# Self-attention and channel filter on one core: the transposition of g moved from TensorE to VectorE's 32x32 blocks and a trip through DRAM

## The chip, the cores and the metric

The kernel runs on one core of one Trainium2 chip. The metric is device time in microseconds (us) of one launch. TensorE multiplies, VectorE and ScalarE move and transform data between PSUM and SBUF, GpSimd works on SBUF alone, SyncE issues nearly all DMAs.

## The reference

Sixteen images of 256 channels and 32x32 pixels, all fp32. Per image:

```python
theta = einsum('bchw,kc->bkhw', x, theta_w)          # 32 rows x 1024 pixels
phi   = pool2(einsum('bchw,kc->bkhw', x, phi_w))     # 32 rows x 256
g     = pool2(einsum('bchw,kc->bkhw', x, g_w))       # 128 rows x 256
beta  = softmax(theta^T phi, axis=-1)                # 1024 x 256
o_in  = g @ beta^T                                   # 128 x 1024
y     = gamma * einsum('bchw,kc->bkhw', o_in, o_w) + x
out   = y + einsum('fc,bchw->bfhw', tpl, y)          # a band of 27 channels, circular
```

The sum over m in `o_in` has to lie on the partitions, so the kernel needs g with m on the partitions: two tiles of 128x128 per image, `gT`, each as a rounded high part and a low part (fp32r), since every product here is made of three fp32r products.

## The kernel before

One block of code per engine, ordered by hand with semaphores. `image(i, par)` is one of the 16 images: pair i, buffer par. Images (0,0) and (0,1) are written out apart; the other 14 are called "mixed" (their channel halves are summed first, `sum_x`). The pipeline is two images deep: while TensorE does the attention of image n, it also projects and scores image n+1, and theta and phi of n+2 are begun.

TensorE's order for a steady image n is `scores_transposed` of n (two halves, L1159), `g_projection` of n+1 h 0, `filter_x` of n, `g_projection` h 1 (L1067 to L1069 serve all of these), `attention_input_high` of n h 0 (L1214, the first reader of `gT_hi` and `gT_lo`), `filter_x`, `scores` of n+1 h 0 (L1143, psX), `attention_input_low` (L1221), `scores` h 1 (psZ), the rest of the attention, `filter_x`, `theta_phi` of n+2 (L1091), **`g_transposed` of n+1 (L1123)**, and the last `add_high_attention` and `add_low_attention` (L1237, L1242).

`g_transposed` is two fp32 transpositions by `ident` into PSUM. ScalarE's `gT_high` (L630) rounds them into `gT_hi`, and VectorE's `gT_low` (L817) subtracts into `gT_lo`; `filter_x` of h 0, f 0 waits for `gT_lo` in order to write the same bank again.

VectorE's order in a steady image n is `gT_low` of n, `theta_low` of n+1 h 0, `pool_phi` twice, `phi_copy`, `pool_g` h 0, `split_phi` (L806), `pool_g` h 1 (L782), `theta_low` h 1 (L789), `maxima` h 0 (L859), `o_in_low`, `maxima` h 1, `o_in_high` and `o_in_low` h 1, `out_of_psum`, then `shifts`, `turn_shifts` (L891, four 32x32 transpositions), `spread_shifts` twice (L899), `out_of_psum`.

GpSimd's order is `sum_x` of n+2 h 0 (L530), `prob_low` of n twice (L488), `sum_x` h 1, `x_low` of n+2 twice (L481).

SyncE's order is the load of x of n+2 in two halves (L333), the store of image n-1 (L392), the edge rows of n+1 in six DMAs (`x_edges`, L359).

Of the kernel before, what the change touches and what calls it, by code (L numbers as in the profile page):

```python
# [33 lines left out]
P = 128  # L34


def attention_then_channel_filter(nc, x, proj_wT, o_w, gamma, ring, out):
# [23 lines left out]
    with ExitStack() as ctx:  # L61
# [42 lines left out]
        phi_aug = sb("phi_aug", [P, 2, M], F32R)  # L104
        phi0_pool = sb("phi0_pool", [K, M])
        g_pool = sb("g_pool", [P, M])
        gT_hi = sb("gT_hi", [P, MT, CG], F32R)
        gT_lo = sb("gT_lo", [P, MT, CG], F32R)
        o_in_hi = sb("o_in_hi", [P, 2, HALF], F32R)
# [92 lines left out]
        g_done = sem("g_done")  # L202
        g_pooled = sem("g_pooled")
        gT_done = sem("gT_done")
        gT_hi_ready = sem("gT_hi_ready")
        gT_lo_ready = sem("gT_lo_ready")
        o_in_done = sem("o_in_done")
# [24 lines left out]

        def diagonal(tile):
            return bass.AP(tensor=tile, offset=0, ap=[[CT * C, P], [C + P, CT], [1, P]])

        block = ctx.enter_context(nc.Block())

# [61 lines left out]
        def gT_bank(i, par):  # L299
            if is_first(i, par):  # L300
                return g_out_ps[:, 0:M]
            if is_last(i, par):
                return tp_g_o_in_ps[:, 0:M]
            return turn_ps[0][:, 0:M]

        def o_in_bank(i, par, h):
# [22 lines left out]
        @block.sync  # L329
        def _(sp):  # L330
            def load_half(i, par, h):
                cols = slice(h * HALF, (h + 1) * HALF)
                sp.dma_start(x_raw[:, par, :, cols], x_v[2 * i + par][:, :, cols]).then_inc(x_loaded[h][par], 16)  # L333

            def load(i, par):
                for h in range(2):
                    load_half(i, par, h)

            for h in range(2):
                for t in range(CT):  # L340
                    cols = slice(h * HALF, (h + 1) * HALF)
                    sp.dma_start(x_raw[:, 0, t, cols], x_v[0][:, t, cols]).then_inc(x0_loaded[h][t], 16)
            load_half(0, 1, 0)
            load_half(0, 1, 1)
            for t in range(CT):
                diagonals = bass.AP(tensor=ring.tensor, offset=t * P, ap=[[1, P], [1, C]])
                sp.dma_start(band_rev[:, t, :], diagonals).then_inc(band_loaded, 16)
            sp.dma_start(o_sb[:], o_w.rearrange("(t p) k -> p t k", p=P)).then_inc(o_loaded, 16)
            for row in range(0, K_EDGE, REACH):
                corners = bass.AP(tensor=ring.tensor, offset=(P - REACH) * (row // REACH % 2), ap=[[1, REACH], [C, CT], [1, P]])  # L350
                sp.dma_start(edge_raw[row:row + REACH], corners).then_inc(edge_w_loaded, 16)
            sp.dma_start(gamma_sb[:], gamma.partition_broadcast(P)).then_inc(gamma_loaded, 16)

            def stack_edges(dst, loaded, parts, first=0):

                for n, part in enumerate(parts, first):
                    for e, rows in enumerate((slice(0, REACH), slice(P - REACH, P))):
                        row = (2 * n + e) * REACH
                        sp.dma_start(dst[row:row + REACH].bitcast(F32), part[rows].bitcast(F32)).then_inc(loaded, 16)  # L359

            def x_edges(i, par):
                for h in range(2):
                    sp.wait_ge(x_lo_ready[h], from_second(1, i, par, 1))
                if is_mixed(i):
                    stack_edges(x_edge[:, par, 0], x_edge_loaded[par], (x_hi[:, par, 0], x_hi[:, par, 0], x_lo[:, par, 0]))
                else:
                    stack_edges(x_edge[:, par], x_edge_loaded[par], (x_hi[:, par], x_hi[:, par], x_lo[:, par]))

            def image0():
                for h in range(2):  # L370
                    for t in range(CT):
                        sp.wait_ge(x0_hi_ready[h][t], 1)
                stack_edges(x_edge[:, 0], x_edge_loaded[0], (x_hi[:, 0], x_hi[:, 0]))
                for h in range(2):
                    for t in range(CT):
                        sp.wait_ge(x0_lo_ready[h][t], 1)
                stack_edges(x_edge[:, 0], x_edge_loaded[0], (x_lo[:, 0],), 2)
                sp.wait_ge(x0_lo_ready[0][0], 1)
                sp.wait_ge(x0_lo_ready[0][1], 1)
                sp.wait_ge(thetaphi0_done, 1)  # L380
                load_half(1, 0, 0)
                sp.wait_ge(x0_lo_ready[1][0], 1)
                sp.wait_ge(x0_lo_ready[1][1], 1)
                sp.wait_ge(thetaphi0_done, 2)
                load_half(1, 0, 1)
                x_edges(0, 1)

            def store(i, par):
                for h in range(2):
                    for f in range(CT):  # L390
                        sp.wait_ge(out_evacuated[h][f], upto(1, i, par, 1))
                sp.dma_start(out_v[2 * i + par], y[:, par]).then_inc(y_stored[par], 16)  # L392

            def image(i, par):
                if is_first(i, par):
                    image0()
                    return
                if has_next_but_one(i, par):
                    for h in range(2):
                        sp.wait_ge(x_lo_ready[h], from_second(1, i, par, 1))  # L400
                    sp.wait_ge(phi_ready, from_second(1, i, par, 1))
                    load(i + 1, par)
                store(*preceding(i, par))
                if has_next(i, par):
                    x_edges(*following(i, par))
                else:
                    for h, f in ((0, 1), (0, 0), (1, 0)):
                        cols = slice(h * HALF, (h + 1) * HALF)
                        sp.wait_ge(out_evacuated[h][f], upto(1, i, par, 1))
                        sp.dma_start(out_v[2 * i + par][:, f, cols], y[:, par, f, cols]).then_inc(y_stored[par], 16)  # L410

            over_images(sp, image)
            sp.wait_ge(y_stored[0], 16 * PAIRS)
            sp.wait_ge(y_stored[1], 16 * (PAIRS - 1 + 4))
# [3 lines left out]
        def _(pool):  # L418
# [94 lines left out]
            def w2_sums():  # L513
# [9 lines left out]
                pool.wait_ge(w2_sum_hi_ready, 1)  # L523
                nc.gpsimd.tensor_tensor(w2_sum_lo[:], w2_sum[:], w2_sum_hi[:].bitcast(F32), ALU.subtract).then_inc(w2_sum_ready, 1)

            def sum_x(i, par, h):

                cols = slice(h * HALF, (h + 1) * HALF)
# [26 lines left out]
            def image(i, par):  # L555
                if is_first(i, par):
                    return
                if has_next_but_one(i, par):
                    sum_x(i + 1, par, 0)
                if has_next(i, par):  # L560
                    for h in range(2):
                        prob_low(i, par, h)
# [11 lines left out]
        def _(act):  # L574
# [154 lines left out]
            def image(i, par):  # L729
# [29 lines left out]
                ln_sums(ni, npar)  # L759
                if has_next_but_one(i, par):  # L760
                    x_high(i + 1, par, 1)
                gT_high(ni, npar)
                if has_next_but_one(i, par):
                    theta_high(i + 1, par, 0)
                out_of_psum(i, par, 1, 1)
# [5 lines left out]
        def _(dve):  # L771
# [37 lines left out]
            def pool_g(i, par, h):  # L809
                if is_second(i, par) and h == 0:  # L810
                    dve.wait_ge(gT_done, 1)
                dve.wait_ge(g_done, upto(2, i, par, h + 1))
                pool2(g_pool[:, h * MH:(h + 1) * MH], g_bank(i, par, h)).then_inc(g_pooled, 1)

            def gT_low(i, par):
                dve.wait_ge(gT_hi_ready, upto(1, i, par, 1))
# [207 lines left out]
            def image(i, par):  # L1024
# [1 line left out]
                if is_first(i, par):  # L1026
                    return
                if not has_next(i, par):
                    gT_low(i, par)
                    prob_low(i, par, 0)  # L1030
                    for t in range(MT):
                        last_prob_low(t)
# [2 lines left out]
                    for h in range(2):  # L1035
                        out_of_psum(i, par, h, 0)
                    return
                gT_low(i, par)
                theta_low(ni, npar, 0)
                pool_phi(ni, npar, 0)  # L1040
                pool_phi(ni, npar, 1)
# [1 line left out]
                pool_g(ni, npar, 0)  # L1043
                split_phi(ni, npar)
                pool_g(ni, npar, 1)
                theta_low(ni, npar, 1)
                maxima(ni, npar, 0)
                o_in_low(i, par, 0)
# [14 lines left out]
        def _(pe):  # L1063
# [47 lines left out]
            def g_transposed(i, par):  # L1111

                if is_first(i, par):
                    pe.wait_ge(ident_r_ready, 1)
                elif is_last(i, par):
                    pe.wait_ge(o_in_lo_ready[1], upto(1, i, par, 0))
                elif not is_second(i, par):
                    pe.wait_ge(out_evacuated[0][0], upto(1, i, par, 0))
                if is_first(i, par) or is_second(i, par):
                    pe.wait_ge(g_pooled, upto(2, i, par, 2))  # L1120
                for t in range(MT):
                    tile = slice(t * P, (t + 1) * P)
                    last = nc.tensor.transpose(gT_bank(i, par)[:, tile], g_pool[:, tile], ident[:])  # L1123
# [39 lines left out]
            def filter_x(i, par, h, f):  # L1163
# [2 lines left out]
                    pe.wait_ge(x0_lo_ready[h][f], 1)  # L1166
                elif is_last(i, par):
                    if (h, f) == (1, 0):
                        pe.wait_ge(gT_lo_ready, upto(1, i, par, 1))
                    elif (h, f) == (0, 1):  # L1170
                        pe.wait_ge(out_evacuated[1][0], upto(1, i, par, 0))
                    else:
                        pe.wait_ge(out_evacuated[h][h], upto(1, i, par, 0))
                elif (h, f) == (0, 0):
                    pe.wait_ge(gT_lo_ready, upto(1, i, par, 1))
                else:
                    if (h, f) == (0, 1):
                        pe.wait_ge(g_pooled, upto(2, *following(i, par), 1))
# [23 lines left out]
            def attention_input_high(i, par, h):  # L1202

                if is_first(i, par):
                    pe.wait_ge(gT_lo_ready, 1)
                    if h == 1:
                        pe.wait_ge(theta_lo_ready, 4)
                        pe.wait_ge(phi_ready, 1)

                if h == 0 or is_first(i, par) or is_last(i, par):  # L1210
                    pe.wait_ge(prob_ready if is_last(i, par) else prob_hi_ready, upto(2, i, par, h + 1))
# [144 lines left out]
            def image(i, par):  # L1356
# [32 lines left out]
                filter_x(i, par, 1, 1)  # L1389
                if has_next_but_one(i, par):  # L1390
                    theta_phi(i + 1, par)
                g_transposed(ni, npar)
                for f in (1, 0):
                    add_high_attention(i, par, 1, f)
                    add_low_attention(i, par, 1, f)
# [39 lines left out]
```

## Time and profile before

| | before |
|---|---|
| median of 3 runs | 269.8 us (269.48 to 270.0) |
| profiled execution | 269.38 us, of which the span is 267.6 us |
| granted TensorE clock | 1.00, mean of the span |
| PE busy | 260.7 us, 97% |
| DVE busy | 223.0 us, 83% |
| ACT busy | 227.3 us, 85% |
| POOL busy | 189.6 us, 71% |
| DMA | 40.10 MB, mean 150 GB/s |

PE is TensorE's matmuls and PEld its weight loads, which overlap them; DVE is VectorE, ACT ScalarE, POOL GpSimd, SPq SyncE's queue. A matmul's time in the profile is its passage through the pipeline, so starts that follow each other closer than the duration are normal: the distance of two starts is what a matmul costs. Between the profile's span and the device time of the same execution lie 1.78 us.

### The profile page before, as it was taken

The numbers are of one execution on the slowest core, as the hardware profiler recorded it, in microseconds if no ns is written. First come the engines' busy times: TensorE is split into PE (matmuls) and PEld (weight loads), VectorE is DVE, ScalarE is ACT, GpSimd is POOL, SyncE is SP. The second block draws the span as 40 slices with busy tenths as digits, with TensorE's granted clock in tenths as the row PEclk, the third lists the DMA queues.
The fourth block names the chain that finished last, engine by engine and source line by source line (L and its number), as shares of the span: only waits on it lengthen the run. The fifth ranks groups of instructions, "written<-read, shape, count | busy, mean of one in ns | idle before, by whom it ended". The sixth has DMA issues, their size and how long they took to land.

```text
span 267.6 us, 4284 instructions
## 1 busy us (share of the span) xinstructions
PE 260.7 (97%) x1168; PEld 190.3 (71%) x1168; DVE 223.0 (83%) x411; ACT 227.3 (85%) x518; POOL 189.6 (71%) x119
## 2 busy tenths in 40 slices
PE   7889999999999999999999999999999999999995
PEld 3456678686876868687686868868686886868863
DVE  4977888888888889888888888889798888978873
ACT  3989779798997979899797989979798897978862
POOL 1598987968687786878678587867868876784200
PEclk9999999999999999999999999999999999999999
DMA  7984446064562626456263654616365461506034
GB/s 206 262 214 80 162 165 180 17 208 157 181 177 107 164 96 203 158 179 182 86 157 118 201 160 177 181 73 175 116 197 165 168 187 61 149 1 197 8 158 159
DMA packets 17380, 40.10 MB, mean 150 GB/s; under 512 B 2654, under 2 KB 3578, under 8 KB 17214
## 3 DMA queue, kind: packets, MB, share of 16 engines
q1 hardware_dynamic: 16682, 39.53, 47.2%
q10 hardware_dynamic: 688, 0.46, 0.5%
q8 instruction: 4, 0.07, 0.1%
q14 instruction: 6, 0.05, 0.1%
HBM read 17.45 MB, written 16.78 MB: 128 GB/s over the span
## 4 chain that ended last, share of the span: by engine, by line
PE 91%; ACT 3%; DVE 2%; DMA 2%; issue 0%; SPq 0%; DVEq 0%
PE psY L1091 11%; PE psY L1214 11%; PE psV L1237 8%; PE psV L1067 7%; PE psV L1068 7%; PE psV L1069 7%; PE psY L1221 5%; PE psV L1242 4%; PE psY L1237 3%; PE psX L1143 3%; PE psZ L1143 3%; PE psX L1159 3%; PE psZ L1159 3%; PE psX L1069 2%; PE psX L1068 2%; PE psX L1067 2%
## 5 line engine op out<-in xcount | busy, mean ns | idle before, releaser
L488 POOL TENSOR_TENSOR prob_lo<-prob,prob_hi 128x1024 fp32r<-128x1024 f32 x30 | 72.0, 2401 | 38.9 <-ACT prob L617 38.9
L481 POOL TENSOR_TENSOR x_lo<-x_raw,x_hi 128x1024 fp32r<-128x1024 f32 x30 | 71.7, 2393 | 13.1 <-ACT x_hi L588 11.6
L530 POOL TENSOR_TENSOR x_raw<-x_raw 128x512 f32<-128x512 f32 x28 | 36.2, 1294 | 0.0
L588 ACT CAST x_hi<-x_raw 128x1024 fp32r<-128x1024 f32 x30 | 31.1, 1038 | 0.4 <-PE psV L1198 0.2
L606 ACT ACTIVATE psX<-psX,neg_max 128x256 f32<-128x256 f32 x60 | 26.8, 446 | 3.5 <-DVE neg_max L859 2.7
L606 ACT ACTIVATE psZ<-psZ,neg_max 128x256 f32<-128x256 f32 x60 | 27.5, 470 | 0.0
L626 ACT ACTIVATE prob_hi<-psX 128x1024 fp32r<-128x1024 f32 x16 | 16.5, 1029 | 9.2 <-PE psX L1159 9.2
L1214 PE MATMUL psY<-prob_hi,gT_hi 128*128 128x512 f32 x60 | 23.8, 397 | 0.3 <-ACT prob_hi L626 0.3
L1214 PE MATMUL psY<-prob_hi,gT_lo 128*128 128x512 f32 x60 | 23.7, 394 | 0.0
L782 DVE TENSOR_REDUCE psY<-psY 32x128 f32<-32x512 f32 x30 | 20.9, 696 | 2.1
L859 DVE TENSOR_REDUCE neg_max<-psX 128x4 f32<-128x1024 f32 x15 | 18.4, 1225 | 4.4 <-PE psX L1143 4.4
L789 DVE TENSOR_TENSOR theta_aug<-psY,theta_aug 32x512 fp32r<-32x512 f32 x30 | 20.6, 686 | 0.9
L826 DVE TENSOR_TENSOR o_in_lo<-psY,o_in_hi 128x512 fp32r<-128x512 f32 x30 | 20.7, 689 | 0.5
L641 ACT COPY y<-psV 128x512 f32<-128x512 f32 x30 | 17.5, 584 | 1.6 <-PE psV L1242 1.6
L1221 PE MATMUL psY<-prob_lo,gT_hi 128*128 128x512 f32 x60 | 18.8, 393 | 0.0
L899 DVE TENSOR_TENSOR theta_aug<-psZ,own_tile 16x512 fp32r<-16x512 f32 x28 | 17.9, 678 | 0.5
L859 DVE TENSOR_REDUCE neg_max<-psZ 128x4 f32<-128x1024 f32 x15 | 18.2, 1216 | 0.0
L593 ACT CAST theta_aug<-psY 32x512 fp32r<-32x512 f32 x30 | 17.3, 575 | 1.1 <-PE psY L1091 0.7
L599 ACT CAST theta_aug<-theta_aug 32x512 fp32r<-32x512 f32 x30 | 17.1, 618 | 0.4
L1091 PE MATMUL psY<-x_raw,proj_raw 128*64 128x512 f32 x64 | 17.0, 615 | 0.1
L822 DVE CAST o_in_hi<-psY 128x512 fp32r<-128x512 f32 x15 | 10.4, 691 | 7.6 <-PE psY L1221 7.6
L626 ACT ACTIVATE prob_hi<-psZ 128x1024 fp32r<-128x1024 f32 x16 | 16.2, 1014 | 0.3 <-PE psZ L1159 0.3
(234 smaller groups left out, 723.0 us busy)
## 6 DMA issues: line engine op xcount, KB each, us to landing
x_raw<-x SPq DMA_DIRECT2D x30, 512.0 KB, 4.5
out<-y SPq DMA_DIRECT2D x15, 1024.0 KB, 4.1
x_edge<-x_hi SPq DMA_DIRECT2D x56, 52.0 KB
x_edge<-x_lo SPq DMA_DIRECT2D x28, 52.0 KB
x_raw<-x SPq DMA_DIRECT2D x4, 256.0 KB, 4.5
x_edge<-x_hi SPq DMA_DIRECT2D x8, 104.0 KB
out<-y SPq DMA_DIRECT2D x3, 256.0 KB, 2.0
x_edge<-x_lo SPq DMA_DIRECT2D x4, 104.0 KB
```

The source lines that it names most:

```text
L481: nc.gpsimd.tensor_tensor(x_lo[:, par, :, cols], x_raw[:, par, :, cols], x_hi[:, par, :, cols].bitcast(F32), ALU.subtract).then_inc(x_lo_r ...
L488: nc.gpsimd.tensor_tensor(prob_lo[:, h], prob[:, h], prob_hi[:, h].bitcast(F32), ALU.subtract).then_inc(prob_lo_ready, 1)
L530: nc.gpsimd.tensor_tensor(x_raw[:, par, 0, cols], x_raw[:, par, 0, cols], x_raw[:, par, 1, cols], ALU.add).then_inc(x_summed[h], 1)
L588: nc.scalar.copy(x_hi[:, par, :, cols], x_raw[:, par, :, cols]).then_inc(x_hi_ready[h], 1)
L606: last = nc.scalar.activation(tiles[:, t, :], tiles[:, t, :], ACT.Exp, bias=neg_max[:, col:col + 1], accum_out=exp_sum[:, col:col + 1])
L626: nc.scalar.activation(prob_hi[:, h], scores_ps[h][:, :, :], ACT.Exp).then_inc(prob_hi_ready, 1)
L859: nc.vector.tensor_reduce(neg_max[:, h * NT:(h + 1) * NT], tiles, AXIS.X, ALU.max, negate=True).then_inc(neg_max_ready, 1)
L1067: nc.tensor.matmul(dst, wh, vh, start=first, stop=False)
L1091: last = nc.tensor.matmul(thetaphi_rows(h), weights, x_raw[:, par, t, h * HALF:(h + 1) * HALF], start=t == 0, stop=t == CT - 1)
L1214: nc.tensor.matmul(o_in_bank(i, par, h), g_part[:, t, :], prob_hi[:, h, t, :], start=t == 0 and g_part is gT_hi, stop=False)
L1221: last = nc.tensor.matmul(o_in_bank(i, par, h), gT_hi[:, t, :], prob_lo[:, h, t, :], start=False, stop=t == MT - 1)
L1237: nc.tensor.matmul(out_bank(i, par, h, f), w2_part, o_in_hi[:, h, :], start=False, stop=False)
```

## The change

VectorE turns the pooled g in 32x32 blocks into `g_blk` right behind `pool_g` h 1. SyncE stores `g_blk` to a DRAM tensor `g_rows` and reads it back with four DMAs, one for each group of 32 partitions, in 64-element runs (256 bytes) so that the blocks land in `gT_raw` at their places. GpSimd makes `gT_hi` and `gT_lo` from `gT_raw`. This is done for the 14 mixed images; the first two keep the old way. `gT_high` of ScalarE, `gT_low` of VectorE and `g_transposed` of TensorE go for these 14. In SyncE's program the new function `turn_g` stands ahead of the load of x.

```diff
+            def turn_g(i, par):
+                sp.wait_ge(g_blocks_turned, from_third(1, i, par, 1))
+                sp.dma_start(g_rows, g_blk[:]).then_inc(g_blocks_stored, 16)
+                sp.wait_ge(g_blocks_stored, 16 * from_third(1, i, par, 1))
+                for q in range(P // SQUARE):
+                    src = g_rows[:, q * 2 * SQUARE:(q + 1) * 2 * SQUARE].rearrange("(r a) e -> a r e", a=SQUARE)
+                    dst = gT_raw[q * SQUARE:(q + 1) * SQUARE, :].rearrange("a (r e) -> a r e", e=2 * SQUARE)
+                    sp.dma_start(dst, src).then_inc(g_turned, 16)
...
                 if is_first(i, par):
                     image0()
                     return
+                if is_mixed(i):
+                    turn_g(i, par)
                 if has_next_but_one(i, par):
                     for h in range(2):
                         sp.wait_ge(x_lo_ready[h], from_second(1, i, par, 1))
...
+            def gT_landed(i, par):
+                pool.wait_ge(g_turned, 16 * (P // SQUARE) * from_third(1, i, par, 1))
+                pool.wait_ge(out_done[1][1], upto(1, i, par, 0))
+
+            def gT_split(i, par):
+                nc.gpsimd.tensor_copy(gT_hi[:].rearrange("p t (r b) -> p t r b", b=SQUARE), turned_g()).then_inc(gT_hi_ready, 1)
+                pool.wait_ge(gT_hi_ready, upto(1, i, par, 1))
+                nc.gpsimd.tensor_tensor(gT_lo[:].rearrange("p t (r b) -> p t r b", b=SQUARE), turned_g(),
+                                        gT_hi[:].rearrange("p t (r b) -> p t r b", b=SQUARE).bitcast(F32),
+                                        ALU.subtract).then_inc(gT_lo_ready, 1)
...
+                if is_mixed(i):
+                    gT_landed(i, par)
                 if has_next_but_one(i, par):
                     sum_x(i + 1, par, 0)
+                if is_mixed(i):
+                    gT_split(i, par)
...
-                gT_high(ni, npar)
...
+            def turn_blocks(i, par):
+                dve.wait_ge(g_pooled, upto(2, i, par, 2))
+                dve.wait_ge(gT_lo_ready, upto(1, i, par, 0))
+                nc.vector.transpose(g_blk[:].rearrange("p (q t a) -> p q t a", t=MT, a=SQUARE),
+                                    g_pool[:].rearrange("p (t q a) -> p q t a", t=MT, a=SQUARE)).then_inc(g_blocks_turned, 1)
...
-                gT_low(i, par)
+                if is_second(i, par):
+                    gT_low(i, par)
...
                 pool_g(ni, npar, 1)
+                turn_blocks(ni, npar)
                 theta_low(ni, npar, 1)
...
                 elif (h, f) == (0, 0):
-                    pe.wait_ge(gT_lo_ready, upto(1, i, par, 1))
+                    if is_second(i, par):
+                        pe.wait_ge(gT_lo_ready, 2)
+                    else:
+                        pe.wait_ge(out_evacuated[0][0], upto(1, i, par, 0))
...
+                elif h == 0:
+                    pe.wait_ge(out_evacuated[1][0], upto(1, i, par, 0))
+                    pe.wait_ge(gT_lo_ready, upto(1, i, par, 1))
...
-                g_transposed(ni, npar)
```

## Rows read from the trace of the kernel before

**Rows 1.** Busy time in a stretch of one steady image: engines (instructions), clock, DMA share, GB/s.

```profile
107.07:122.76 15.69, 15.69 (x74) 11.68 (x73) 13.59 (x26) 13.98 (x32) 12.05 (x7) 1.00 0.48 154
```

**Rows 2.** Timeline of PE, from 128.6: start, us, engine, line, operation, form, count.

```profile
128.61 0.44 PE L1123 MATMUL psV<-ident,g_pool 128*128 128x128 f32 x2
128.81 0.48 PE L1237 MATMUL psV<-o_in_hi,w_hi 128*128 128x512 f32 x1
129.12 0.39 PE L1237 MATMUL psV<-o_in_hi,w_lo 128*128 128x512 f32 x1
129.36 0.39 PE L1242 MATMUL psV<-o_in_lo,w_hi 128*128 128x512 f32 x1
```

**Rows 3.** Groups by form: busy us, mean ns of one, idle before and its releaser.

```profile
L630 ACT CAST gT_hi<-psV 128x256 fp32r<-128x256 f32 x14 | 5.2, 375 | 12.9 <-PE psV L1123 12.9
L817 DVE TENSOR_TENSOR gT_lo<-psV,gT_hi 128x256 fp32r<-128x256 f32 x14 | 5.8, 415 | 0.0
```

**Rows 4.** Timeline of DVE behind split_phi, in one image and the next.

```profile
119.46 0.41 DVE L806 TENSOR_TENSOR phi_aug<-psY,phi_aug 32x256 fp32r<-32x256 f32 x1
119.90 0.69 DVE L782 TENSOR_REDUCE g_pool<-psX 128x128 f32<-128x512 f32 x1
120.62 0.69 DVE L789 TENSOR_TENSOR theta_aug<-psY,theta_aug 32x512 fp32r<-32x512 f32 x1
121.52 1.22 DVE L859 TENSOR_REDUCE neg_max<-psX 128x4 f32<-128x1024 f32 x1 [0.20 <-PE psX L1143]
...
136.25 0.69 DVE L789 TENSOR_TENSOR theta_aug<-psY,theta_aug 32x512 fp32r<-32x512 f32 x1
```

**Rows 5.** Timeline of PEld and PE for scores, in the same two images.

```profile
120.65 0.62 PEld L1143 LDWEIGHTS psX<-phi_aug,theta_aug 96*128 96x128 f32 x4
121.55 0.66 PEld L1143 LDWEIGHTS psZ<-phi_aug,theta_aug 96*128 96x128 f32 x4
...
121.78 0.64 PE L1143 MATMUL psZ<-phi_aug,theta_aug 96*128 96x256 f32 x4
...
137.25 0.66 PEld L1143 LDWEIGHTS psZ<-phi_aug,theta_aug 96*128 96x128 f32 x4
```

**Rows 6.** VectorE by tile: count, ns min/median/max, first and last start, form.

```profile
L891 DVE STREAM_TRANSPOSE psZ<-shift_parts x56: 214/215/219, 49.0 to 254.1; 32x32 f32<-32x32 f32 x56
...
L904 DVE CAST x_hi<-x_raw x1: 426/426/426, 3.8 to 3.8; 128x512 fp32r<-128x512 f32 x1
```

**Rows 7.** Timeline: spread_shifts on DVE and the weight loads of scores_transposed behind it.

```profile
128.84 1.28 DVE L899 TENSOR_TENSOR theta_aug<-psZ,own_tile 16x512 fp32r<-16x512 f32 x2
...
130.52 0.42 PEld L1159 LDWEIGHTS psZ<-theta_aug,phi_aug 112*128 112x128 f32 x2
```

**Rows 8.** Timeline of POOL: a 128x256 split at 32.67, a steady image at 130.66.

```profile
32.67 0.40 POOL L509 CAST band_mix_hi<-band_mix 128x256 fp32r<-128x256 f32 x1
33.15 0.73 POOL L511 TENSOR_TENSOR band_mix_lo<-band_mix,band_mix_hi 128x256 fp32r<-128x256 f32 x1
...
130.66 1.30 POOL L530 TENSOR_TENSOR x_raw<-x_raw 128x512 f32<-128x512 f32 x1
133.03 2.40 POOL L488 TENSOR_TENSOR prob_lo<-prob,prob_hi 128x1024 fp32r<-128x1024 f32 x1 [1.07 <-ACT prob L617]
```

**Rows 9.** Timeline of PE: the first matmul that reads gT in that image.

```profile
134.69 0.39 PE L1214 MATMUL psY<-prob_hi,gT_hi 128*128 128x512 f32 x1
```

**Rows 10.** Timeline of SyncE's queue: edge rows, then the load of x.

```profile
120.25 1.53 SPq L359 DMA_DIRECT2D x_edge<-x_lo  x2
122.19 0.96 SPq L333 DMA_DIRECT2D x_raw<-x  x2
```

**Rows 11.** From issue to landing: first x's halves issued at 122 to 123, then the last image's stores (L410).

```profile
DMA to landing us min/median/max: 3.8/4.1/4.5
...
DMA to landing us min/median/max: 2.0/2.0/2.1
```

**Rows 12.** DMA share and GB/s in the last columns, a stretch behind x's landing.

```profile
128.00:129.00 1.00, 1.00 (x7) 0.39 (x4) 0.93 (x5) 0.23 (x1) 0.69 (x1) 1.00 0.00 0
```

More of the change, by code:

```diff
@@ L106, in attention_then_channel_filter @@
         g_pool = sb("g_pool", [P, M])
+        g_blk = sb("g_blk", [P, M])
+        gT_raw = sb("gT_raw", [P, M])
+        g_rows = nc.dram_tensor("g_rows", (P, M), F32, kind="Internal").ap()
         gT_hi = sb("gT_hi", [P, MT, CG], F32R)
@@ L204, in attention_then_channel_filter @@
         gT_done = sem("gT_done")
+        g_blocks_turned = sem("g_blocks_turned")
+        g_blocks_stored = sem("g_blocks_stored")
+        g_turned = sem("g_turned")
         gT_hi_ready = sem("gT_hi_ready")
@@ L234, in diagonal, with turned_g @@
             return bass.AP(tensor=tile, offset=0, ap=[[CT * C, P], [C + P, CT], [1, P]])
+        def turned_g():
+            return gT_raw[:].rearrange("p (r t b) -> p t r b", t=MT, b=SQUARE)
         block = ctx.enter_context(nc.Block())
@@ L301, in gT_bank @@
                 return g_out_ps[:, 0:M]
-            if is_last(i, par):
-                return tp_g_o_in_ps[:, 0:M]
             return turn_ps[0][:, 0:M]
@@ L1037, in image @@
                     return
-                gT_low(i, par)
+                if is_second(i, par):
+                    gT_low(i, par)
                 theta_low(ni, npar, 0)
@@ L1114, in g_transposed @@
                     pe.wait_ge(ident_r_ready, 1)
[L1115 to L1120, printed above, removed]
+                pe.wait_ge(g_pooled, upto(2, i, par, 2))
                 for t in range(MT):
@@ L1168, in filter_x @@
                     if (h, f) == (1, 0):
-                        pe.wait_ge(gT_lo_ready, upto(1, i, par, 1))
+                        pe.wait_ge(o_in_lo_ready[1], upto(1, i, par, 0))
                     elif (h, f) == (0, 1):
@@ L1174, in filter_x @@
                 elif (h, f) == (0, 0):
-                    pe.wait_ge(gT_lo_ready, upto(1, i, par, 1))
+                    if is_second(i, par):
+                        pe.wait_ge(gT_lo_ready, 2)
+                    else:
+                        pe.wait_ge(out_evacuated[0][0], upto(1, i, par, 0))
                 else:
```

## The prediction

> **What bounds the kernel now.** I read three views in this order: the page's busy table, the busy time of one steady image, and the timelines of single engines around the lines that the change touches. The page has PE at 97% of the span. A steady image takes 15.69 us, PE is busy in all of it, and the clock is granted in full, 1.00 [rows 1]; the next engines, ACT with 13.98 and DVE with 13.59, have under 2.2 us free. So the kernel is bound by the length of TensorE's stream, and what is cut from the stream counts in full, unless another engine's chain has less slack than the cut. The reader is to look for two things: what the transpositions take of the stream, and how much room the chains have into which the new work is put. The count of images is 14 throughout.
>
> **What is removed.** In TensorE's stream the two transpositions start at 128.61, the next matmul at 128.81, the one behind it at 129.12, and the one behind that at 129.36 [rows 2]. Matmuls of this size follow each other 0.24 us apart (129.12 to 129.36), so from 128.61 the second one would come at 128.85 without the transpositions: 129.12 - 128.85 = 0.27 us gained. The low end is the plain distance 128.61 to 128.81, 0.20, if the longer step behind them (0.31) is the price of leaving the fp32 matmuls and stays. I take 0.27, as nothing else in the stream has such a step. 14 x 0.27 = 3.8 us (2.8 at the low end).
>
> ScalarE loses 0.375 us per image and VectorE 0.415 [rows 3]. Neither gives anything: ScalarE was idle ahead of its piece, waiting for TensorE (12.9 us in all) [rows 3], and what follows waits for TensorE's next matmuls; VectorE's piece stands ahead of a stretch that ends in split_phi, which waits for ScalarE's phi (L652), and ScalarE's chain to it hangs on scores_transposed, not on gT. In the image whose split_phi starts at 119.46 pool_g h 1 follows at once and ends at 120.59 [rows 4]; that moment stays where it is relative to scores_transposed.
>
> **What is added on VectorE.** One transposition of 128x256 between pool_g h 1 and theta_low h 1. Its nearest row is the 32x32 one, 215 ns [rows 6]; for more columns, 256 cost 415 ns and 512 cost 690 [rows 3, 4], which is 1.08 ns per column. 215 + 224 x 1.08 = 456 ns. With 0.03 us for the step to the next instruction, as from 120.59 to 120.62 [rows 4], theta_low starts 0.49 us later. Low end: a cast from SBUF to SBUF takes only 426 ns for 512 columns [rows 6], about 0.53 ns per column above its fixed part by the same reckoning, so 215 + 224 x 0.53 = 334 ns, 0.36 with the step. High end: eight block columns at 215 each, 1.72 us; I hold that far off, since 32 columns at 215 ns leave little beyond a fixed part of some 140 ns (415 - 256 x 1.08). If the blocks don't overlap, (215 - 140) x 8 + 140 = 740 ns is more likely. I take 0.49.
>
> The Trainium skill (VectorE: DVE Perf Modes, The three transpose paths) gives 311 ns for 128x128 in bf16; an estimate from it for twice the columns is 311 + 128 x 1.08 = 449 ns, beside my 456 from the rows. No row here shows a wide transposition.
>
> Who waits for that: scores h 1 on TensorE needs theta_low h 1. Theta_low ends at 121.31, and TensorE takes such a release within 0.06 us (pool_g ends at 120.59, the load of scores h 0 starts at 120.65) [rows 4, 5], so the load could be at 121.37; it is at 121.55 and could be as late as 121.59 without moving its matmul at 121.78, as a load takes 0.19. Slack 0.22 us. In the next image theta_low ends at 136.94 and the load is at 137.25 [rows 4, 5]: slack 0.29. So TensorE stalls 0.49 - 0.22 = 0.27 in one image and 0.20 in the other, mean 0.235. That is nearly all of the 0.27 that the transpositions gave.
>
> The second chain from there is maxima, the exponentials on ScalarE, the shifts, spread_shifts, scores_transposed h 1. Maxima h 0 started at 121.52 and now starts behind theta_low, at 121.82: 0.30 later. Spread_shifts ended at 130.12 and the load of its reader was at 130.52 [rows 7]: slack 0.34 with the 0.06. TensorE comes 0.27 earlier there and has stalled 0.27 before, so the two still meet in time. It costs nothing more, but it has 0.04 us left; it caps any gain: if VectorE's part were shorter by d, this chain would let TensorE have d too.
>
> VectorE's new wait for gT_lo_ready (GpSimd, done near 117.5 in this image by the reckoning below, 3 us before) has behind it theta_low, maxima and so all of the above. It is cheap as long as GpSimd isn't late.
>
> **What is added on GpSimd.** A cast and a subtraction of 128x256: 0.40 and 0.73 us, and from the cast's start to the end of the subtraction 33.88 - 32.67 = 1.21 [rows 8]. They come between sum_x (ends 131.96) and prob_low (133.03, idle 1.07 before it) [rows 8]: prob_low moves by 1.21 - 1.07 = 0.14 and ends at 135.6; its reader stands between the two scores, near 137 [rows 5]. gT_lo would be ready at 133.17; its first reader starts at 134.69 with its load about 0.2 before [rows 9]: slack 1.3 us. The strided form could cost up to twice the rows, 2.4 us, and this would still only use up that slack. Cost 0. The wait for out_done is met before 130.66, as it ends on the matmul at 129.36 [rows 2].
>
> **What is added on SyncE.** The edge rows are issued until 121.78 and x's load follows at 122.19 [rows 10]. Now come first the store of 128 KB, a wait for its landing, and four reads. VectorE's blocks are ready at 121.07, before SyncE gets there. The store lands in 2.0 us for 256 KB [rows 11]; an issue costs 0.48 (0.96 for two) to 0.77 (1.53 for two) [rows 10], so four cost 1.9 to 3.1; I take 1.9, from the loads with 128 partitions. x's load is issued 4.0 us later, at 126.2, and its first half lands 3.8 us behind [rows 11], at 130.0. It was needed at 130.66 [rows 8], and GpSimd may be late by the 1.3 us of above before TensorE feels it: the limit is 131.9. Margin 1.9 us, so cost 0. The reads themselves land about 128, before GpSimd asks. Between 128 and 129 the DMAs are at rest [rows 12], so there is room for the moved load. Behind turn_g on SyncE stand the load, the store of the last image and the edge rows; the store's wait ends on VectorE's next out_of_psum, some 9 us after 122.19, so neither is moved.
>
> **Sum.** Per image -0.27 + 0.235 = -0.035; times 14, -0.5 us. On the profiled execution: 269.38 - 0.5 = 268.9. The median shown is 0.4 above that execution, so 269.3.
>
> **Rivals.**
> (a) The turn is cheaper, as in the low end (0.36), or TensorE's release has more room than I read. Stall 0.105 in the mean, gain 0.165 per image, 2.3 us: 267.5. For it: SBUF on both sides, as in the fast cast. Against: the 32x32 row already has its source in SBUF and shows no such rate.
> (b) The trip through DRAM is late. The place is the wait of GpSimd ahead of sum_x and of gT_split; it decides when x's first half lands after 131.9, which means a detour of 5.9 us instead of 4.0. With issues at 0.77 (+1.2), a store that lands in 3 us (+1.0) and a load held 0.5 by the reads in front of it, it is 6.7: 0.8 us late in each image, for each image's trip starts from the stalled stream anew. 11 us more: 280; half of that, 274 to 275, is as likely. For it: 512 runs of 256 bytes have no row here. Against: idle DMAs.
> The Trainium skill (DMA: Bandwidth & Descriptors, the quick table at its head) wants transfers of at least 512 bytes for full rate, which speaks for (b); these reads have 256. The skill also says (VectorE: DVE Perf Modes, Rules for kernel authors) to transpose 128x128 on TensorE where PSUM will do as destination, as it did here; by it the kernel comes out no faster, which is what (b) and (c) make of it.
> (c) The turn is dearer, 0.74: stall 0.77 - 0.255 = 0.515, less 0.27: +0.245 per image, 3.4 us: 273. Or the transpositions gave only 0.20: +0.5 us for the forecast.
> (d) The stream isn't bound as I think and nothing changes; the forecast is almost this one.
>
> **How the numbers follow.** Forecast 0.5 (269.3; with the two small doubts of 0.07 per image, 268.3 to 270.3), (a) 0.24, (b) 0.14, (c) 0.12. The range goes from 267.2, inside (a)'s low end, to 273.5, which takes in (c) and the beginning of (b). A difference under 0.2%, 0.54 us, is about what a measurement of this kernel can't tell from none. The forecast lies at that bound: of its 0.5, 0.2 fall on faster, 0.25 on the same, 0.05 on slower. With (a) faster is 0.42 and, with a little of (a) and (c) near nothing, same 0.33, slower 0.25.
>
> **What would show it.** Right: no L1123 in the 14 images; a DVE transposition of about 0.46 us ahead of L789; the weight load of scores h 1 (psZ) idle 0.2 to 0.3 us, released by DVE's theta; the period 15.6 to 15.7; x's first half issued near 126.2 and sum_x still without idle time for DMA. Wrong: POOL idle ahead of sum_x with a DMA as releaser (b); a transposition far from 0.46 (a, c); a new wait of scores_transposed for DVE beyond 0.1 us (the second chain mis-sized).

## The result, and the profile after

The changed kernel has a median of 268.5 us in 12 runs (268.25 to 270.36), the kernel before 269.35 us in 12 (269.04 to 270.89). The ratio is 0.9962, with a 95% interval of 0.9945 to 0.9979: 0.4% faster, about 1.0 us. The profiled spans are 267.6 and 266.8 us. Ratios here and below compare executions in the chip's fast state; one of e11's four fell into its slower state and isn't in the ratio.

The busy times of one steady image after the change, in the columns of [rows 1]:

```profile
106.92:122.56 15.64, 15.64 (x72) 11.44 (x71) 13.70 (x27) 13.82 (x31) 13.10 (x9) 1.00 0.56 171
```

The image is 0.05 us shorter, TensorE still fills it, the clock is still granted in full. GpSimd has one more us of work (12.05 before), VectorE 0.11 more, ScalarE 0.16 less, and the DMA share rose from 0.48 to 0.56. A longer measure is the distance of ten images, from the first scores matmul of one image to that of the tenth image behind it. Timelines of PE of the kernel before, then of the changed one:

```profile
73.74 0.63 PE L1143 MATMUL psX<-phi_aug,theta_aug 96*128 96x256 f32 x4
...
230.72 0.63 PE L1143 MATMUL psX<-phi_aug,theta_aug 96*128 96x256 f32 x4
```

```profile
73.50 0.63 PE L1180 MATMUL psX<-phi_aug,theta_aug 96*128 96x256 f32 x4
...
229.84 0.63 PE L1180 MATMUL psX<-phi_aug,theta_aug 96*128 96x256 f32 x4
```

(230.72 - 73.74) / 10 = 15.698 us per image before, (229.84 - 73.50) / 10 = 15.634 after: 0.064 less, times 14 is 0.9 us, which is the result. All experiments below are read by this period too, since the start of an execution shifts the whole time: the first of these two matmuls stands at 73.30 in the profile of e2 and at 74.57 in that of e3, with the same period behind it. The period is that of the one profiled execution.

**What went from TensorE's stream.** Its timeline behind theta_phi, to be laid beside [rows 2]:

```profile
127.34 1.03 PE L1133 MATMUL psY<-x_raw,proj_diff 128*64 128x512 f32 x4
128.30 0.50 PE L1280 MATMUL psV<-o_in_hi,w_hi 128*128 128x512 f32 x1
128.64 0.39 PE L1280 MATMUL psV<-o_in_hi,w_lo 128*128 128x512 f32 x1
128.87 0.39 PE L1285 MATMUL psV<-o_in_lo,w_hi 128*128 128x512 f32 x1
```

The transpositions are gone, but the long step behind the first matmul is still there: 128.30 to 128.64 is 0.34, where an ordinary step is 0.23. Before it was 0.31 [rows 2]. So it doesn't belong to the transpositions. In both kernels it stands behind the last fp32 matmul, so the likely owner is the passage from fp32 to fp32r matmuls; no run takes theta_phi away to show that. From 128.61 to 129.12 there were 0.51 us [rows 2] and now there are 0.34: the transpositions gave 0.17 us per image.

**What VectorE's turn takes.** VectorE behind split_phi, beside [rows 4]:

```profile
118.97 0.41 DVE L841 TENSOR_TENSOR phi_aug<-psY,phi_aug 32x256 fp32r<-32x256 f32 x1 [0.45 <-ACT phi_aug L688]
119.41 0.69 DVE L817 TENSOR_REDUCE g_pool<-psX 128x128 f32<-128x512 f32 x1
120.14 0.45 DVE L853 STREAM_TRANSPOSE g_blk<-g_pool 128x256 f32<-128x256 f32 x1
120.61 0.69 DVE L824 TENSOR_TENSOR theta_aug<-psY,theta_aug 32x512 fp32r<-32x512 f32 x1
121.33 1.23 DVE L900 TENSOR_REDUCE neg_max<-psX 128x4 f32<-128x1024 f32 x1
```

The turn takes 0.45 us, and theta_low starts 0.47 later than it would. The idle time ahead of maxima [rows 4] is gone and split_phi waits 0.45 for ScalarE: VectorE's loss of gT_low gave only a longer wait there. The scores on PEld and PE, beside [rows 5]:

```profile
120.19 0.66 PEld L1180 LDWEIGHTS psX<-phi_aug,theta_aug 96*128 96x128 f32 x4
...
121.35 0.54 PEld L1180 LDWEIGHTS psZ<-phi_aug,theta_aug 96*128 96x128 f32 x4 [0.27 <-DVE theta_aug L824]
```

```profile
120.42 0.63 PE L1180 MATMUL psX<-phi_aug,theta_aug 96*128 96x256 f32 x4
...
121.36 0.74 PE L1180 MATMUL psZ<-phi_aug,theta_aug 96*128 96x256 f32 x4
121.94 0.40 PE L1257 MATMUL psY<-prob_hi,gT_hi 128*128 128x512 f32 x1
```

The new wait is there, 0.27 us by the row. But its four loads run in 0.54 instead of 0.66: before, they start at 121.55, 121.78, 121.90 and 122.02, and now at 121.35, 121.46, 121.58 and 121.70. The first load used to stand 0.23 ahead of the second where 0.12 is enough, so it can come 0.11 later for nothing. Of the wait 0.11 us reach the stream: from the first scores matmul to the first one behind the second group it is 121.94 - 120.42 = 1.52 us. Before it was 1.41, by these two rows of the timeline of PE before:

```profile
120.84 0.63 PE L1143 MATMUL psX<-phi_aug,theta_aug 96*128 96x256 f32 x4
...
122.25 0.40 PE L1214 MATMUL psY<-prob_hi,gT_hi 128*128 128x512 f32 x1
```

So -0.17 + 0.11 = -0.06 per image, the period's difference.

**GpSimd and SyncE.** GpSimd's timeline, beside [rows 8], and the first load that needs gT:

```profile
130.45 1.30 POOL L562 TENSOR_TENSOR x_raw<-x_raw 128x512 f32<-128x512 f32 x1
131.69 0.41 POOL L552 CAST gT_hi<-gT_raw 128x256 fp32r<-128x256 f32 x1
132.18 0.74 POOL L554 TENSOR_TENSOR gT_lo<-gT_raw,gT_hi 128x256 fp32r<-128x256 f32 x1
132.87 2.40 POOL L508 TENSOR_TENSOR prob_lo<-prob,prob_hi 128x1024 fp32r<-128x1024 f32 x1
```

```profile
133.97 0.19 PEld L1257 LDWEIGHTS psY<-prob_hi,gT_hi 128*128 128x128 f32 x1
```

The split comes at its rows' price, 1.2 us, in spite of its strided form; it takes the place of the idle 1.07 us, and gT_lo is ready at 132.92, 1.05 us before the load. SyncE's queue, beside [rows 10], and its landings, beside [rows 11] (the page's issue rows: size, median us to landing):

```profile
121.52 0.52 SPq L399 DMA_DIRECT2D g_rows<-g_blk  x1
123.63 1.75 SPq L404 DMA_DIRECT2D gT_raw<-g_rows  x4
125.66 1.00 SPq L340 DMA_DIRECT2D x_raw<-x  x2
```

```profile
x_raw<-x SPq DMA_DIRECT2D x30, 512.0 KB, 4.6
...
g_rows<-g_blk SPq DMA_DIRECT2D x14, 128.0 KB, 2.0
gT_raw<-g_rows SPq DMA_DIRECT2D x56, 32.0 KB, 1.8
```

The detour is 125.66 - 121.52 = 4.1 us. x's first half lands 4.0 us after its issue, at 129.7, ahead of sum_x at 130.45. The reads of 256-byte runs land in 1.8 us.

### The profile page after: what moved, and what is told of

Same layout as the page of the kernel before. It is cut to its first block, busy times and chain, and to the rows that moved or that the text cites. A ratio compares the mean times of both kernels' runs of the same rounds, so it can differ in the third digit from the quotient of the medians.

```text
span 266.8 us, 4379 instructions
## 1 busy us (share of the span) xinstructions
PE 259.9 (97%) x1140; PEld 186.5 (70%) x1140; DVE 224.5 (84%) x411; ACT 224.7 (84%) x504; POOL 204.5 (77%) x147
## 4 chain that ended last, share of the span: by engine, by line
PE 93%; ACT 2%; DMA 2%; DVE 2%; issue 0%; SPq 0%; DVEq 0%
PE psY L1133 11%; PE psY L1257 11%; PE psV L1280 9%; PE psV L1109 7%; PE psV L1110 7%; PE psV L1111 7%; PE psY L1264 5%; PE psV L1285 4%; PE psZ L1180 3%; PE psZ L1196 3%; PE psY L1280 3%; PE psX L1180 3%; PE psX L1196 3%; PE psX L1110 2%; PE psX L1111 2%; PE psX L1109 2%
## 5 line engine op out<-in xcount | busy, mean ns | idle before, releaser
L635 ACT CAST theta_aug<-theta_aug 32x512 fp32r<-32x512 f32 x30 | 17.1, 618 | 0.4
L662 ACT ACTIVATE prob_hi<-psZ 128x1024 fp32r<-128x1024 f32 x16 | 16.2, 1015 | 0.3 <-PE psZ L1196 0.3
L653 ACT ACTIVATE prob<-psX 128x1024 f32<-128x1024 f32 x16 | 16.3, 1020 | 0.0
```

The costliest lines, as they stand in the source:

```text
L662: nc.scalar.activation(prob_hi[:, h], scores_ps[h][:, :, :], ACT.Exp).then_inc(prob_hi_ready, 1)
```

## The experiments

Three readings of the result stand against each other. T1: the transpositions were worth 0.17 us per image, the turn's place takes 0.11 back, and the rest costs nothing. T0, that of the prediction: 0.27 and 0.235. T2: the DRAM trip or GpSimd's split is what takes the gain.

**e1: the turn behind theta_low.**

```diff
                 pool_g(ni, npar, 1)
-                turn_blocks(ni, npar)
                 theta_low(ni, npar, 1)
+                turn_blocks(ni, npar)
                 maxima(ni, npar, 0)
```

> The changed kernel with the one instruction turn_blocks moved behind theta_low h 1, so that theta_low no longer waits for it. Theory as now read from the trace after (T1): the transpositions gave 0.17 us per image, the turn takes 0.11 back through the weight load of scores h 1; that goes, except for a few hundredths by the maxima chain: 267.2 us against 269.4 before. Theory of the prediction (T0): 0.27 gained and 0.235 taken back, so without the stall the second chain lets through about 3 us: 266.2. Rival (T2): the stall isn't what takes the gain, the trip through DRAM or GpSimd's split is: 268.5, as the change.

Measured: 267.44 us, ratio to before 0.9912 (0.9886 to 0.9939). The period is (228.70 - 73.47) / 10 = 15.523, 0.11 below that of the change. The stall was 0.11 and came from theta_low alone; T1 holds, T2 doesn't. The maxima chain is at its limit here: spread_shifts ends at 129.52, the weight load behind it (scores_transposed h 1) starts at 129.57, which is 0.50 behind that of h 0 where e2 has 0.47.

**e2: the turn behind maxima.**

```diff
-                turn_blocks(ni, npar)
                 theta_low(ni, npar, 1)
                 maxima(ni, npar, 0)
+                turn_blocks(ni, npar)
                 o_in_low(i, par, 0)
```

> The changed kernel with turn_blocks moved behind maxima h 0, so that neither theta_low nor maxima waits for it; the store to DRAM starts up to 1.3 us later, within the 2 us of margin. T1: all of the 0.17 per image, 2.4 us: 267.0. T0: all of 0.27, 3.8 us: 265.6. T2: 268.5 or, if the DRAM trip is what costs, worse: 269.5 and more.

Measured: 266.84 us, ratio 0.9896 (0.9871 to 0.9921): 1.0% faster than before and the fastest kernel of this study. VectorE, then the first scores matmuls of two images ten apart on PE:

```profile
119.60 0.69 DVE L824 TENSOR_TENSOR theta_aug<-psY,theta_aug 32x512 fp32r<-32x512 f32 x1
120.56 1.22 DVE L900 TENSOR_REDUCE neg_max<-psX 128x4 f32<-128x1024 f32 x1 [0.27 <-PE psX L1180]
121.70 0.43 DVE L853 STREAM_TRANSPOSE g_blk<-g_pool 128x256 f32<-128x256 f32 x1
122.06 0.65 DVE L867 TENSOR_TENSOR o_in_lo<-psY,o_in_hi 128x512 fp32r<-128x512 f32 x1
```

```profile
73.30 0.63 PE L1180 MATMUL psX<-phi_aug,theta_aug 96*128 96x256 f32 x4
...
228.53 0.63 PE L1180 MATMUL psX<-phi_aug,theta_aug 96*128 96x256 f32 x4
```

The period is 15.523, as in e1: the maxima chain, which e1 still delayed, just has room enough. The later start of the trip costs nothing in the period either, though SyncE now waits for the turn (16.6 us in 14 times). The difference between e1 and e2 in the medians lies inside their intervals.

**e3: the removal alone.**

```diff
-                turn_blocks(ni, npar)
...
-                if is_mixed(i):
-                    turn_g(i, par)
...
-                if is_mixed(i):
-                    gT_landed(i, par)
...
-                if is_mixed(i):
-                    gT_split(i, par)
...
-                    pe.wait_ge(gT_lo_ready, upto(1, i, par, 1))
```

> The changed kernel with nothing of the new work: no turn_blocks, no DMAs, no split on GpSimd for the 14 images (they use the gT of the second image, so the output is another). It is what the removal of the two transpositions and of the two PSUM pieces is worth by itself. T1: 0.17 x 14 = 2.4 us: 267.0. T0: 0.27 x 14 = 3.8 us: 265.6. T2: also 267.0 or less, and then e5, with the trip but no turn, stands well above it.

The kernel leaves out the turn, the trip and the split, and its output isn't that of the reference. The e5 that the expectation names, the trip without a turn, wasn't run; e2 against this kernel answers its question. Measured: 267.78 us, ratio 0.9930 (0.9904 to 0.9956); the six runs go from 266.79 to 269.14. The period is (229.77 - 74.57) / 10 = 15.520: 0.178 below before, and the same as in e1 and e2. So the removal is worth 0.178, not 0.27, and in e2 turn, trip and split together cost 0.003. That the median is 0.94 above e2's doesn't lie in the steady images. Most of it lies outside the span: between span and device time lie 1.8 to 2.0 us in three of the six executions and 2.8 to 3.2 in the other three (2.7 in only one of e2's six), and the medians of the spans are only 0.35 apart, 265.35 and 265.0. The profiled execution is the slowest of the six; its first scores come at 74.57 instead of 73.30, and ScalarE waited for x's first pieces (4.0 us in 3 times, against 2.4 in one before). Whether this kernel starts later as a rule wasn't tried.

**e4: the turn added to the kernel before.**

```diff
                 pool_g(ni, npar, 1)
+                turn_blocks(ni, npar)
                 theta_low(ni, npar, 1)
```

> The kernel before with only the VectorE transposition added at the place where the change has it; nobody reads its output. T1: +0.11 x 14 = 1.5 us: 270.9. T0: +0.235 x 14 = 3.3 us: 272.7. T2: below +0.5 us: 269.4 to 269.9.

Measured: 270.99 us, ratio 1.0056 (1.0034 to 1.0079), 1.5 us. The period is (233.10 - 74.77) / 10 = 15.833, 0.135 above before, nearer to T1's 0.11 than to T0's 0.235.

**e10: two turns at that place.**

```diff
-                nc.vector.transpose(g_blk[:].rearrange("p (q t a) -> p q t a", t=MT, a=SQUARE),
+                for n in range(2):
+                    nc.vector.transpose(g_blk[:, n].rearrange("p (q t a) -> p q t a", t=MT, a=SQUARE),
```

> The kernel before with two VectorE transpositions of g at that place instead of the one of e4 (whose period is 0.13 us above before's 15.70). It asks why one turn of 0.47 us costs 0.13 where a slack of 0.255 was read. Theory S (the slack is really 0.35, since the scores' weight loads catch up 0.1 us): 0.94 - 0.35 = 0.59 per image, period 16.3, 8 us: 277.5. Rival F (the slack is 0.255 as read, but only half of a late release reaches TensorE's stream): 0.5 x 0.685 = 0.34 per image, 4.8 us: 274.2.

Measured: 275.45 us, ratio 1.0222 (1.0193 to 1.0252), period (235.93 - 74.51) / 10 = 16.142, 0.444 above before. VectorE, then PEld:

```profile
122.70 0.77 DVE L819 STREAM_TRANSPOSE g_blk<-g_pool 128x256 f32<-128x256 f32 x2
123.49 0.69 DVE L790 TENSOR_TENSOR theta_aug<-psY,theta_aug 32x512 fp32r<-32x512 f32 x1
```

```profile
124.23 0.53 PEld L1151 LDWEIGHTS psZ<-phi_aug,theta_aug 96*128 96x128 f32 x4 [0.64 <-DVE theta_aug L790]
```

The two turns overlap and take 0.79 us together, not the 0.94 that both theories reckoned with; as they were written, 0.59 and 0.34, neither met the 0.444. Worked out again with 0.79, S says 0.79 - 0.35 = 0.44, which is what was measured, and F says 0.5 x (0.79 - 0.255) = 0.27. Against e4: 0.32 us more of turn cost 0.31 more of period. So the slack is 0.34 to 0.35, and beyond it a late release counts in full. The reading of 0.255 missed the 0.11 by which the first load stood too early.

**e9: four transpositions in the kernel before.**

```diff
-                for t in range(MT):
+                for t in range(MT) if is_first(i, par) or is_second(i, par) else (0, 1, 0, 1):
                     tile = slice(t * P, (t + 1) * P)
                     last = nc.tensor.transpose(gT_bank(i, par)[:, tile], g_pool[:, tile], ident[:])
```

> The kernel before with each of the two transpositions of the 14 images issued twice. T1 (two of them cost 0.17 us, the long step behind them belongs to leaving the fp32 matmuls and is paid once): +0.17 x 14 = 2.4 us: 271.8. T0 (two cost 0.27): +3.8 us: 273.2.

Measured: 272.02 us, ratio 1.0107 (1.0088 to 1.0126). The period is (232.80 - 73.91) / 10 = 15.889, 0.191 above before. Two transpositions cost 0.18 to 0.19 whether taken away or added. Behind four of them the long step is 0.32, as it is 0.31 behind two and 0.34 behind none.

**e6 and e7: three and six more reads ahead of x's load.**

```diff
                     sp.dma_start(dst, src).then_inc(g_turned, 16)
+                for e in range(3):
+                    q = e % 4
+                    src = g_rows[:, q * 2 * SQUARE:(q + 1) * 2 * SQUARE].rearrange("(r a) e -> a r e", a=SQUARE)
+                    dst = spare[q * SQUARE:(q + 1) * SQUARE, e // 4, :].rearrange("a (r e) -> a r e", e=2 * SQUARE)
+                    sp.dma_start(dst, src).then_inc(g_turned, 16)
```

In both runs GpSimd's wait for the reads (`gT_landed`) is raised to take in the new ones.

> The changed kernel with three more reads of g_rows per image, into a tile that nobody reads, so that x's load is issued about 1.35 us later (0.45 per issue in the trace after). Theory of the margin (M): in the trace after x's first half lands at 129.7, sum_x starts at 130.45 and gT_lo is ready 1.05 us before its first reader's load, so 1.8 us are free: no cost, 268.5. Rival (N): there is no such margin, any delay of x's load counts: 1.35 - 0.8 = 0.55 per image, 7.7 us: 276.

> The same with six more reads, x's load 2.7 us later. M: 2.7 - 1.8 = 0.9 us per image, 12 us: 280 to 281, with TensorE's first matmul on gT waiting for GpSimd. N: 2.7 - 0.8 = 1.9 per image, 27 us: 295. If the reads overlap more than their issues suggest, less.

Measured: e6 268.70 us, ratio 0.9979 (0.9964 to 0.9994); e7 275.03 us, ratio 1.0198 (1.0173 to 1.0223). In e6 GpSimd does wait for x, and TensorE doesn't notice:

```profile
132.12 1.29 POOL L568 TENSOR_TENSOR x_raw<-x_raw 128x512 f32<-128x512 f32 x1 [0.52 <-DMA x_raw<-x]
133.36 0.40 POOL L558 CAST gT_hi<-gT_raw 128x256 fp32r<-128x256 f32 x1
```

Its steady images are 15.62 to 15.65 us apart, as those of the change, but for two near the start, so the delay (x's load issued 5.6 us behind the store of g instead of 4.1) is free and N falls. In e7 the load comes 7.0 us behind the store, the images are between 15.54 and 17.05 us apart, and PEld and PE wait for gT_lo. What GpSimd waits for is x and not the added reads: 6.3 us in 11 times in e6, 19.7 us in 12 times in e7, and for a read only once in each, in the last image, which no load of x follows. The limit lies between 1.4 and 2.9 us more than the change, as M has it (1.8), but the price above it, 6.5 us over the change or 0.47 per image, is half of what M gave.

**e11: nine more reads.** The edit is e7's with 9 for 6.

> The changed kernel with nine more reads per image instead of e7's six, x's load 1.4 us later again. Theory H (a stall on gT in one image comes behind the point from which the next image's trip starts, so the next image has that much more room, and only every second image stalls): e7's 0.47 per image plus half of 1.4: 1.2 per image, 16 us above the change: 285. Rival E (every trip starts anew from the stalled stream): 0.47 + 1.4 = 1.9 per image, 26 us: 295.

Measured: 291.26 us (four executions, 288.56 to 293.54), ratio 1.0747 (1.0687 to 1.0806), 22.8 us over the change, 1.6 per image. H gave 1.2 and E 1.9; it lies between them, and neither is shown. The images are from 15.54 to 20.52 us apart. At first long and short ones alternate, as H has it: 18.91, 16.47, 20.52, 16.70, 19.41, 15.85, 18.17; behind that the short ones are 16.2 to 17.1 and GpSimd waits for x in every image. The sums of H and E also hold nothing for the clock. Its mean was 0.976 in the profiled execution, and between 61 and 134 us the images had 0.90 to 0.94. PE, once during and once behind such a stretch:

```profile
94.58 0.77 PE L1263 MATMUL psY<-prob_hi,gT_hi 128*128 128x512 f32 x1 [3.04 <-issue]
95.15 0.63 PE L1263 MATMUL psY<-prob_hi,gT_lo 128*128 128x512 f32 x1
...
100.95 0.39 PE L1263 MATMUL psY<-prob_hi,gT_lo 128*128 128x512 f32 x1
```

TensorE had stood idle for 3.04 us, and then ran at a granted clock of 0.50, the lower of its two levels, until 100.7, with steps of 0.43 where 0.23 is usual. A mean of 0.976 over a span of 289.9 is an estimated 7 us of the time. How a late trip adds up stays open.

**e8: the trip behind x's load.**

```diff
-                if is_mixed(i):
-                    turn_g(i, par)
                 if has_next_but_one(i, par):
...
                     load(i + 1, par)
+                    if is_mixed(i):
+                        turn_g(i, par)
+                if is_mixed(i) and not has_next_but_one(i, par):
+                    turn_g(i, par)
```

> The changed kernel with turn_g behind x's load on SyncE, no longer ahead of it. The store of g then waits in the queues behind 1 MB. M: it lands near 126.5, the reads near 130, GpSimd asks for them at 130.45: no cost, 268.5; the order of the two doesn't matter. Rival: g lands later than 131.5 and costs up to 1 us per image: 270 to 282.

Measured: 269.20 us, ratio 0.9994 (0.9975 to 1.0013). SyncE and GpSimd:

```profile
122.65 1.00 SPq L340 DMA_DIRECT2D x_raw<-x  x2
123.70 0.47 SPq L399 DMA_DIRECT2D g_rows<-g_blk  x1
128.31 1.76 SPq L404 DMA_DIRECT2D gT_raw<-g_rows  x4
```

```profile
131.56 1.30 POOL L564 TENSOR_TENSOR x_raw<-x_raw 128x512 f32<-128x512 f32 x1 [0.16 <-DMA gT_raw<-g_rows]
```

The store of g now waits for x's 1 MB: 4.6 us go by until the reads instead of 2.1, and GpSimd waits for them (5.4 us in 8 times, the longest 2.4). The steady images are still 15.62 to 15.64 apart, but one near the start is 16.92. So M holds in the steady part, and the whole is 0.7 us above the change, of which the one long image is the likely place.

## Why the prediction was right, and which steps missed

- **What bounds the kernel**: held. TensorE's stream fills the image before and after, at a granted clock of 1.00.
- **What the transpositions give** (0.27, low end 0.20): missed, this term of the sum was mis-sized. It is 0.178 by e3 and 0.191 by e9, below even the low end. The step that failed is the choice of 0.27: the long step of 0.31 behind them was put down to the transpositions "as nothing else in the stream has such a step"; it stays in the trace after, at 0.34. The prediction had named this as the doubt. It priced it at +0.5 us, which is what the whole would then have cost over the kernel before; against the forecast 0.07 per image are 1.0 us.
- **ScalarE's and VectorE's removed pieces give nothing**: held. Split_phi waits 0.45 for ScalarE now, and e3, where all of this is gone and nothing is added, gains 0.178, no more than the stream's own step shows (0.17).
- **The turn's length** (0.456 us, 0.49 with the step): 0.445 and 0.47.
- **The stall at scores h 1** (0.27 and 0.20, mean 0.235): the right place, releaser and weight load, and the load's new wait is 0.27 as forecast (3.6 us in 13 times in all). The step that failed is that this wait reaches TensorE's stream whole: 0.11 of it does in the change, and e4 costs 0.135. The slack was read from the first weight load alone as 0.22 and 0.29; e4 and e10 put it at 0.34 to 0.35.
- **The second chain meets in time**: held. Spread_shifts ends at 129.91 in the change and its reader's load starts at 130.04, so 0.07 us are left by the prediction's reckoning, which had 0.04. That this chain caps any further gain didn't come true at this size: e1 moves maxima alike, has a shorter stall by 0.11 and loses nothing against e2.
- **GpSimd** (slack 1.3, cost 0): held, with 1.05 us left and a split of 1.2 us.
- **SyncE and the DRAM trip** (detour 4.0 us, x's half landed 3.8 later, margin 1.9): held. The detour is 4.1, the landing 4.0, and e6 and e7 have the limit between 1.4 and 2.9 more. Rival (b) had the right place and decision point, but its price, the whole lateness in each image, was too high in e7 by about two; in e11 1.6 per image came of the 1.9 that it would give.
- **The sum** (-0.035 per image, -0.5 us): the two mis-sized terms, 0.09 and 0.12, nearly cancelled, and -0.06 per image, about 1 us, was measured. That the sum is so near is in this part luck; each term alone would have been wrong by more than the result. In medians the change took off 0.85 us, from 269.35, where the forecast of 269.3 took 0.5 off the 269.8 of the three executions shown, so 0.45 of its distance to 268.5 is the base. Rival (a) had 0.105 for the stall because TensorE's release might have more room, which is what happened, but it kept 0.27 for the transpositions and came out at 267.5.
- **The rule of the Trainium skill** that a 128x128 transposition belongs on TensorE where PSUM will do (VectorE: DVE Perf Modes, Rules for kernel authors) would have it the other way: here e2, with the turn on VectorE, is 1.0% faster. The measurement decides for this kernel, where TensorE has no idle time and VectorE about 2 us per image. The prediction's estimate for the turn from the Trainium skill's 311 ns (the same page, The three transpose paths), 449 ns, is beside 445 measured. The 512 bytes that the Trainium skill wants for full rate (DMA: Bandwidth & Descriptors, Specifications) aren't tested here, as no run has the reads in longer runs of bytes; with 256, e2's period is within 0.003 us of that of e3, which has no trip.

## What to carry to other kernels

Before an operation is moved off the bounding engine, find out what the stream does at that place without it: a long step next to it may belong to its neighbours, and a doubled or removed copy of it measures its price in one run. Work that is moved to another engine goes behind what the bounding engine waits for next: one position further down VectorE's order turned 0.4% into 0.9%, and two into 1.0%. A slack read from the first load behind a wait can be too small, as here: the loads behind it can make up part of a late start. Adding the operation twice measures the slack.

## What the runs showed of the hardware

- Behind the last fp32 matmul ahead of fp32r ones one step is longer than the usual 0.23 us: 0.34 behind theta_phi, 0.31 and 0.32 with two and four fp32 transpositions between.
- Two 128x128 fp32 transpositions in a dense stream cost TensorE 0.18 us when removed and 0.19 when added.
- A 128x256 fp32 transposition in 32x32 blocks takes VectorE 0.445 us, and two in a row 0.77: the second adds 0.32.
- 128 KB through DRAM, stored and read back in 256-byte runs by four DMAs, take 2.1 us to the first read's issue, 1.75 to issue the four, and 1.8 to land; behind 1 MB in the same queue the first part takes 4.6.
- The weight loads of four matmuls of 256 columns took 0.54 us behind a late release (steps of 0.12) and 0.66 in the ordinary stream (a first step of 0.23).
- In e11 the granted clock stood at 0.50 for some 6 us behind an idle time of TensorE of 3.04 us, and the steps of 512-column matmuls were 0.43 us.
